# AdaLN block, 8 cores: the second gate's three steps a pair later, two products of the output weights in the last pair, one weight split behind two affines

### Which function is being tuned?

```python
mod = (silu(c) @ wmod).reshape(4, 6, 1, -1)
sa, ca, ga, sb, cb, gb = (mod[:, i] for i in range(6))
ga = (2 * (ga >= 0) - 1) * jnp.maximum(jnp.abs(ga), 0.25)      # first gate
gb = (2 * (gb >= 0) - 1) * jnp.maximum(jnp.abs(gb), 0.25)      # second gate
h = layernorm(x) * (1 + ca) + sa
x = x + ga * (causal_attention(h, Wq, Wk, Wv) @ Wo.T + bo)     # 16 heads of 64
h = layernorm(x) * (1 + cb) + sb
x = x + gb * (h @ W.T + b + lora_of_top2_experts(h))           # 8 experts, rank 16
```

### Which lines change?

The second gate's three steps (its sign, its absolute value, and the clipped product of both) are taken in pair 5 in place of pair 4, in the same slots 7, 8 and 9. Of the eight products of the output weights, two are taken in slots 0 and 1 of pair 7, and pair 6 keeps six, two each in slots 7 and 9 and one each in slots 8 and 10. The bias times the gate is taken in slot 3 of pair 6 in place of slot 1. In the start phase, the low part of V's first weights is computed behind the last two affines and their low parts, in place of ahead of them.

```diff
+GATE_PAIR = {2: 0, 5: 1}
...
-SCALE_SLOTS = {7: (0, 1), 8: (2, 3), 9: (4, 5), 10: (6, 7)}
+SCALE_SLOTS = {(PAIRS - 2, 7): (0, 1), (PAIRS - 2, 8): (2,), (PAIRS - 2, 9): (3, 4), (PAIRS - 2, 10): (5,),
+               (PAIRS - 1, 0): (6,), (PAIRS - 1, 1): (7,)}
...
-            first_w_lo(2, first_v_in)
             for i in range(AFFINE_ACT, len(FIRST_STEPS)):
                 last_affine(i)
             for i in range(AFFINE_ACT, len(FIRST_STEPS)):
                 last_low(i)
+            first_w_lo(2, first_v_in)
...
-                    if j in GATE_SUM_SLOTS and n and n % STEPS_PER_VECTOR == 0 and n // STEPS_PER_VECTOR <= ROWS:
-                        gate_step(n // STEPS_PER_VECTOR - 1, GATE_SUM_SLOTS.index(j))
-                    if n == PAIRS - 2 and j == 1:
+                    if j in GATE_SUM_SLOTS and n in GATE_PAIR:
+                        gate_step(GATE_PAIR[n], GATE_SUM_SLOTS.index(j))
+                    if n == PAIRS - 2 and j == 3:
                         scale_bias()
-                    if n == PAIRS - 2:
-                        for k in SCALE_SLOTS.get(j, ()):
-                            scale_wo(k)
+                    for k in SCALE_SLOTS.get((n, j), ()):
+                        scale_wo(k)
```

### What did one profiled run look like?

One profiled execution on the slowest core, in us unless ns is written; L12 is line 12 of the kernel. 1 busy time (PEld: TensorE's weight loads), 2 busy tenths in 40 slices (PEclk: granted clock), 3 DMA queues, 4 the chain that ended last, 5 costly groups with the idle time before them and its releaser, 6 DMA issues. The chain is left out here.

```text
span 527.5 us, 7301 instructions; the slowest of 8 cores (525.8 to 527.5 us)
## 1 busy us (share of the span) xinstructions
PE 481.1 (91%) x2613; PEld 409.2 (78%) x2613; DVE 399.0 (76%) x778; ACT 265.2 (50%) x490; POOL 107.6 (20%) x60
## 2 busy tenths in 40 slices
PE   0499999999999999999997999999998999999994
PEld 0477787888778878887885888888775877889994
DVE  4898769669848876975789498586988778994853
ACT  1397556647545645664673375454459327333110
POOL 1097303013011110301210111110009800001110
PEclk9999999999999999999999999999998999999998
DMA  8999435224430602433146337113926241001011
GB/s 231 337 335 289 125 79 160 80 81 95 145 81 26 181 33 82 120 120 100 55 128 165 116 83 236 41 40 109 273 98 220 67 115 41 1 1 41 40 42 40
DMA packets 16148, 61.33 MB, mean 116 GB/s; under 512 B 2160, under 2 KB 2544, under 8 KB 15088
## 3 DMA queue, kind: packets, MB, share of 16 engines
q1 hardware_dynamic: 16112, 60.87, 38.2%
HBM read 54.57 MB, written 2.10 MB: 107 GB/s over the span
## 5 line engine op out<-in xcount | busy, mean ns | idle before, releaser
L610 PE MATMUL psX<-hT_hi,W_hi 128*128 128x512 f32 x280 | 113.5, 406 | 0.0
L610 PE MATMUL psX<-hT_lo,W_hi 128*128 128x512 f32 x280 | 110.1, 393 | 0.0
L610 PE MATMUL psX<-hT_hi,W_lo 128*128 128x512 f32 x280 | 109.9, 393 | 0.0
L508 POOL TENSOR_TENSOR W_lo<-W_in,W_hi 128x1024 fp32r<-128x1024 f32 x21 | 50.9, 2427 | 252.0 <-ACT W_hi L893 252.0
L817 ACT ACTIVATE PT_hi<-psT 128x512 fp32r<-128x512 f32 (+1 forms) x96 | 47.2, 527 | 54.4 <-PE psT L578 54.1
L994 DVE TENSOR_SCALAR Pb<-Pb,rinv 128x256 f32<-128x256 f32 (+1 forms) x64 | 61.9, 966 | 0.3
L610 PEld LDWEIGHTS psX<-hT_hi,W_lo 128*128 128x128 f32 x280 | 52.6, 188 | 11.0
L610 PEld LDWEIGHTS psX<-hT_lo,W_hi 128*128 128x128 f32 x280 | 52.8, 189 | 8.9
L610 PEld LDWEIGHTS psX<-hT_hi,W_hi 128*128 128x128 f32 x280 | 52.8, 188 | 8.9
L1002 DVE TENSOR_TENSOR PT_lo<-psT,PT_hi 128x512 fp32r<-128x512 f32 (+1 forms) x96 | 54.3, 592 | 3.5 <-ACT PT_hi L817 3.3
L594 PE MATMUL psPV<-PT_hi,Vs 128*128 128x256 f32 x192 | 47.3, 284 | 5.6 <-DVE PT_lo L1002 3.9
(11 more groups left out here) (260 smaller groups left out, 978.8 us busy)
## 6 DMA issues: line engine op xcount, KB each, us to landing
late_w<-in_wlate SPq DMA_DIRECT2D x32, 512.0 KB, 5.5
W_in<-in_wqkv SPq DMA_DIRECT2D x23, 512.0 KB, 4.7
early_w<-in_wearly SPq DMA_DIRECT2D x16, 512.0 KB, 13.3
Ww_in<-in_w SPq DMA_DIRECT2D x4, 1160.0 KB, 9.9
xn<-in_x SPq DMA_DIRECT2D x8, 512.0 KB, 10.1
Qx<-Qs SPq DMA_DIRECT2D x16, 256.0 KB, 3.8
Wo_in<-in_wo SPq DMA_DIRECT2D x4, 1024.0 KB, 11.6
xt<-in_x SPq DMA_DIRECT2D x4, 512.0 KB, 6.6
```

The lines of the kernel that those rows point to most:

```text
L508: pool.tensor_tensor(out=W[1][:, part, :, :], in0=W_in[:, n % 2, :, :], in1=W[0][:, part, :, :].bitcast(F32), op=ALU.subtract).then_inc(w_ ...
L610: last = pe.matmul(out, weight, moving, start=i == 0, stop=i == ZMM - 1)
```

### What were the times without the change?

| | |
|---|---|
| time, median of 3 runs | 529.26 us (528.83 to 529.33) |
| the profiled execution's own time, and its span on the slowest core | 529.25 us, 527.5 us |
| PE, VectorE, ScalarE, GpSimd busy | 91%, 76%, 50%, 20% of the span |
| PE idle in the stretch 255 to 300 us (pair 4's end) | 3.7 of 45 us |
| the second gate's three steps on VectorE in pair 4, start and length | 278.2: 0.69; 281.8: 1.22; 285.9: 1.22 us |
| product of one 128x1024 block of the output weights with the gate | 1.21 to 1.23 us, 8 of them, 371.4 to 388.2 us |
| PE idle before the first step that needs the last two affines | 1.71 us, ending at 53.57 |
| V's first projection on PE, first matmul | 56.01 us |
| `bo_b`, `LB_in`, from issue to landing (512 KB each) | 7.9, 9.1 us |
| `Qx` of pair 6, from issue to landing (256 KB each) | 5.1 and 6.3 us |

### Faster or slower?

Run time went up by 2.0%.

| | before | after |
|---|---|---|
| time, median of the undisturbed executions | 529.3 us | 540.5 us |
| ratio of the times | | 1.0196, 95% interval 1.0164 to 1.0228 |
| span of core 1, whose rows are shown throughout | 527.5 us | 535.0 us |
| first scores of pair 0 on PE, core 1 | 61.75 | 62.46 |
| first scores of pair 4 | 241.53 | 242.20 |

The change makes the kernel slower by 2.0%, some 10 us. The profiled execution after was the shortest of all, 537.83 us. Times are of undisturbed executions: where fewer are named than were made, two or four cores of one die ran slower in the rest, in kernels of either kind, and core 1, whose rows are shown, was not among them in any profiled execution. Ratios and the differences worked out from them compare means, so they can differ a little from the difference of two medians.

The account below looks back on a forecast made before the run. TensorE was taken to bound the eight pairs. From 529.3 us, gains of 3.7, costs of 1.7 on VectorE and 3.5 from the DMA queue gave 530.8 us, range 528.4 to 533.0.

Parts of the forecast that it names:

- The queue holds back the exchange: Before pair 6: second gate ready near 333.1 us, so Q's exchange is issued at 335 in place of 316.3.
- The size of that stall: Before pair 6's first scores: exchange lands 5 to 6 us after issue, near 341; TensorE stands still about 3.2 us.
- the opposite case: Before pair 6: 1 MB and exchange land by 338.5, stall under 1 us, time 528.2; faster by over 0.2% had chance 0.14.
- About another 1, mostly covered: Pair 6: the slice behind the exchange delays the next row maximum about 1 us, mostly covered; with the stall 3.5 in all.
- The start phase was to give 0.6 us: Start phase: affines no longer wait behind the 2.19 us split, but V's projection needs it; about 0.6 us won.
- VectorE's moves: Moved steps and products win about 1.9 us in pair 4 and 1.2 in 6, cost 1.0 in 5 and 0.7 in 7.
- 1 to 4: In the eight pairs TensorE idles 1 to 4 us in 45, mostly on low parts that VectorE delivers late.
- the one microsecond allowed for it: Pair 5, slots 7 to 9: VectorE has under a microsecond idle, so the gate's steps delay low parts there, costing 1.0 us.

### Why the prediction had the direction and missed the size

The main cause of the 2.0% is the wait of the DMA queue for the second gate. With the gate's steps a pair later, the exchange of Q for pair 6 is issued at 332.7 us in place of 316.3, in one row of 3 MB of transfers. TensorE stands still for 6.8 us before the first scores of pair 6 (5.2 to 7.5 by core) and then has half its clock for over 4 us. With the queue's wait and its two loads put behind the exchange, and all else as changed, the kernel took 532.4 us in place of some 540.5, beside 530.6 for the kernel before; with the gate's steps back in pair 4 it took 531.7.

Point by point:

- **The queue holds back the exchange: right in mechanism.** The gate was expected ready at 333.1; it was at 331.9. The exchange was expected to go out at 335; its two halves went out at 332.7 and 333.3. The scores without the wait would have run at 337.05, where 337.9 was expected.
- **The size of that stall: the step that failed.** The prediction put it at 3.2 us, with an exchange that lands 5 to 6 us after issue near 341. The exchange went out 2 us earlier than forecast and still landed later, 9.3 to 10.5 us after issue, at 343.75 (7.2 to 11.2 us by core). The stall was 6.8 us, 3.6 more than forecast. The 5 to 6 us came from an exchange issued 5 us behind the two loads; here it was issued 0.5 us behind them, with three more loads of 512 KB right behind it. By the DMA view the core's queue moved 0.25 MB from 331 to 336 us, another 1.03 until 340 and 0.57 until 343, about 2.1 MB in all when the exchange was down; only 1.5 MB were asked for up to and with the exchange, so later ones took a share. With the exchange issued ahead of the two loads it landed after 3.1 to 3.8 us. So the opposite case, in which 1 MB and the exchange are down by 338.5 and the stall is under 1 us, did not come: at 340 the queue had moved only 1.3 MB in all. The Trainium skill, "DMA: Bandwidth & Descriptors", section "Queues, rings and completion order", says that the descriptors of one queue are consumed in ring order on each of the 16 engines while completion isn't first in, first out per issuer; the trace agrees as far as a later load's bytes moved before the exchange's last.
- **The clock behind the stall: no term in the sum.** After 6.8 us of idle TensorE had 0.54 of its clock for 4.45 us, which is 2.0 us more by that estimate; pair 6 took 1.5 us longer than in the kernel without the stall. The Trainium skill, "TensorE: Matmul & The Clock Gate", section "What's actually happening", names the two levels, 2.4 GHz when busy and 1.2 GHz after idling; the matmuls here agree, one every 0.43 us after the stall (0.63 us each) and one every 0.23 before (0.39 each).
- **"About another 1, mostly covered" for the slice of weights behind the exchange, 0.3 in the sum: held here.** On core 1 TensorE waits for VectorE only once in the 45 us behind the stall, for 0.16 us. With the exchange issued first, that same slice became the late one (VectorE waited 6.26 us, TensorE 2.90 and then half clock), and the kernel was still 5.1 us slower than before, in its one undisturbed execution.
- **The start phase was to give 0.6 us: wrong in sign.** With the split alone moved the kernel was 1.7 us slower (ratio 1.0032, 1.0012 to 1.0053). The affines did come sooner, and on core 1 the 1.71 us wait ahead of their matmuls went; V's projection began at 54.71 in place of 56.01 in the changed kernel, a bigger gain than forecast. But the queue waits for that very split before it issues a 512 KB slice, which now goes 1.4 us ahead of the first exchange in place of 5.3 us; the exchange lands 4.0 to 6.6 us after issue in place of 3.1 to 3.7, and TensorE waits 0.8 to 2.9 us for it, on two of the eight cores with some 1.5 us of lost clock behind. The program's text had both waits of the queue, and the prediction followed only one.
- **VectorE's moves: right in direction, too hopeful in size.** Won 1.9 and 1.2 us in pairs 4 and 6 and lost 1.0 and 0.7 in 5 and 7, that is 1.4 net, was the forecast. The trace has 1.7 in pair 4, 1.1 at the wait in pair 6, a loss of 1.2 in pair 5 and 1.1 in pair 7. Two readings under it were loose: TensorE's idle time in the kernel before is 0.5 us in pairs 1, 3 and 5, not 1 to 4, and VectorE had gaps of 1.07, 0.40 and 0.66 us from 320.8 to 329.4 in pair 5, more than the one microsecond allowed for it. With both causes of a late exchange mended (the queue's wait and its two loads behind the exchange, the split back in its place) the pairs give 0.6 us net where 1.4 was forecast: 1.7 and 1.1 won, 1.1 and 1.2 lost. That kernel was 1.2 us faster than before (ratio 0.9977, 0.9967 to 0.9987).

Put together, 3.6 us of the stall, 2.0 of the clock, some 2.3 in the start phase and 0.8 on VectorE were missing from the sum, and the 0.3 for the slice was not needed: 530.8 + 8.7 - 0.3 = 539.2 us, between the 537.83 of the profiled execution and the median of 540.5. This is an estimate that mixes rows of one core with differences of whole kernels. In the profiled execution the two slowest cores (535.9 and 536.0 us) are those on which the clock fell in the start phase too: pair 0 takes 46.0 us there, 44.5 on the other six. The other executions take up to 540.7, with cores of 538.9 us at a lower mean clock. Later landings and more such falls of the clock are likely behind this, but that is only argued: those executions have no trace.

### What carries over to other kernels?

When work moves on a compute engine, list every wait on its signal, and those of the DMA queue first: a queue in program order turns one late signal into lateness of everything behind it, wanted or not. Issue what is needed next ahead of a wait for something that is needed late. For a transfer that was held back, take its time from issue to landing from a stretch where as many bytes are in flight with it, and if the matmul engine will stand still for some microseconds, add the time at half clock that follows.

### What did the runs show of the hardware?

- The same 256 KB exchange took 3.1 to 3.8 us from issue to landing at the head of a row of transfers, 5.1 and 6.3 us when issued 5 us behind 1 MB, and 9.3 to 10.5 us right behind 1 MB with 1.5 MB following (all on core 1; by core 4.0 to 6.7 and 7.2 to 11.2 for the last two).
- TensorE's clock fell with waits much shorter than 6.8 us, and the length of the wait alone did not decide it. After a wait of 2.75 us in the start phase (gate's steps back in pair 4, core 1) the granted clock was 0.50 over the next 2.33 us, and it was 0.50 for 4 us after the wait of 2.90 us in the kernel with the exchange issued ahead of the two loads; after a wait of 1.99 us it was 1.00 (two views below, the first of the kernel with the gate's steps back, the second of the changed one). But in the same two kernels a wait of 2.80 us (core 6) left the clock at 1.00 over the next 3.6 us, and one of 1.87 us (core 6) was followed by 0.64 over the next 3.35 us. Where the clock fell in the start phase pair 0 took 45.8 to 47.2 us, else 44.5.

```profile
62.67:65.00 2.33, 2.33 (x7) 1.94 (x8) 1.26 (x4) 0.99 (x3) 0.00 (x0) 0.50 0.72 174
```

```profile
62.46:66.00 3.54, 3.54 (x17) 2.92 (x18) 1.27 (x4) 1.06 (x3) 0.58 (x1) 1.00 0.75 241
```
